# First sample's set-up of a hypergraph and attention kernel: adjacency in row blocks, weights after it, gather first

## Chip, cores and metric
One core of a Trainium2 chip. The time is that of the device for one call over all 16 samples, in microseconds, and the median of several runs stands for a kernel. TensorE (PE in the profile), VectorE (DVE), ScalarE (ACT), GpSimd (POOL) and SyncE (SP) run instruction streams of their own and meet only at semaphores; SP and ScalarE also issue the DMAs, each on a queue of its own.

## What is computed
For each of 16 samples, x is 512 nodes by 256 features and adj is 512 by 512. Two layers follow one another, each with its input added and a layer norm (over the 256 features, without scale) behind it:
```
def hypergraph_conv(x, adj, W, b):
    H = (adj != 0)                          # incidence, nodes by edges
    w = adj[:, 0, :]                        # edge weights: first row
    Dn = 1 / (H @ w);  Be = 1 / H.sum(axis=nodes)
    m = Be * (H.T @ (x @ W.T))              # gather to the edges
    return Dn * (H @ m) + b                 # scatter to the nodes
layer 0: h = layer_norm(relu(hypergraph_conv(x, adj, W1, b1))) * gamma + beta
         x = norm(x + hypergraph_conv(h, adj, W2, b2) + x)
layer 1: A = adj * exp(leaky_relu(scores of x));  T = A / row sums of A
         x = norm(x + relu(x @ Wk[0] + T @ x @ Wk[1] + T @ T @ x @ Wk[2] + biases))
```

## The kernel before
Everything is in float32. A tile of 512 nodes lies as four blocks of 128 rows on the 128 partitions, so adj_sb is 128 x (4 x 512). Operands of matmuls are split into a high part (rounded to the matrix engine's float32 format) and a low part (the rest), as inc is exact and needs no low part: a product over x is one with node_hi and one with node_lo.

Each engine's stream is written out by hand. It begins with a function layer0 that loads and prepares the weights and takes sample 0 through its first layer, and then come 16 bodies, one for each sample r: layer 1 of sample r beside layer 0 of sample r + 1. Before the bodies there is no other sample to work on; layer0 is the set-up.

What the set-up does before the change, by name and line:
- SP loads adj_sb in one DMA of 1 MB (load_adj, L341), x_sb (L347), then three columns gamma, beta, b1 in 4-byte elements (L357), rows of biases (L359 to L365) and the second adjacency. ScalarE issues the weights: W1 (L463), W2 (L464), Wk (L465), Wv (L466). W1 and W2 are put into the half of adjT that sample 0 doesn't use, so in the rows their names read adjT<-in_L_gnn_W_dram.
- VectorE makes inc from adj_sb (L743), node_hi (L745) and node_lo from x_sb (split_input), and w1_lo (w1_low).
- TensorE transposes adj_sb in 16 blocks into four PSUM banks (transpose_adj, L1076), then W1 (transpose_w1, L1033), then multiplies inc with node_hi and node_lo, 32 matmuls (gather1), then transposes W2 (transpose_w2, L1040), and scatters with 32 more (scatter1). Behind that come the column sums of the scaled W2 (sum_w2, L1048 and L1052), the transposes of the result (turn) and the product with W1 (hidden).
- ScalarE copies the transposed adjacency out of PSUM (copy_adjT, L595), the high part of W1 (split_w1, L471), and after Be the gathered edges (split_edges, L495), then W2 (copy_w2, L477).
- VectorE makes incT, the transposed incidence, from adjT (L754), two columns of edge_hi from its first entries (L756 and a subtraction), beta_wide (widen_beta, L677: it shares a buffer with X_pair), Be (L763, L765), edge_lo (L768), the scaled W2 (scale_w2, L688) and Dn (degrees).
- GpSimd doubles x and adds b2 (double_x, L404 and L407) once x and b2 have landed.

Lines with L667 are one helper of VectorE, a subtraction that makes a low part; L1063 is the one matmul of every product. PSUM has eight banks: gather1 and scatter1 write banks 0 to 3, W1's transposes banks 4 and 5, W2's bank 6 and 7, and the first adjacency's transposes banks 6, 7, 0 and 1, so gather1 has to wait until adjT is copied.

## Time and profile before
| | |
|---|---|
| median of 3 runs | 880.23 us (879.8 to 884.06) |
| the profiled execution | 882.47 us |
| its span, first to last instruction | 880.7 us |
| TensorE busy | 844.6 us, 96% |
| VectorE busy | 670.1 us, 76% |
| ScalarE busy | 491.5 us, 56% |
| GpSimd busy | 223.1 us, 25% |
| chain that ended last | PE 83%, DVE 5%, ACT 5%, issue 3%, POOL 2%, DMA 1% |

The span is what the trace shows; the time of the run is a little longer, as starting and ending the program lie outside. Busy shares are averages over the whole span: here the set-up is some 5% of it, and behaves in another way than the 16 bodies. The chain is followed back from the last instruction to what released each step. The granted clock is printed as 1.00 for the first microseconds, before its first record, so TensorE's pace there is read from the matmuls' durations.

### The profile page before, as it was taken

The page shows a single profiled execution, that of the slowest core. Times are in us where ns is not written, and L with a number is a line of the kernel's source. Part 1 is how long each engine was busy: PE and PEld are TensorE (multiplying, and loading weights), DVE is VectorE, ACT ScalarE, POOL GpSimd, SP SyncE. Part 2 cuts the span into 40 slices and gives each one's busy share as a digit, 9 for nine tenths or more (in the row PEclk, how much of TensorE's full clock was granted, in tenths as well). Part 3 has the DMA queues.
Part 4 walks back from the last instruction along what each step waited for, and adds up shares of the span by engine and source line. Part 5 has one row for each costly group of instructions (what it writes and reads, how often), then busy time and mean ns, then how long its engine had stood idle before and what let it go on. Part 6 is the DMA issues. An engine that isn't in the chain of part 4 may idle for free.

```text
span 880.7 us, 16205 instructions
## 1 busy us (share of the span) xinstructions
PE 844.6 (96%) x6240; PEld 798.7 (91%) x6240; DVE 670.1 (76%) x1656; ACT 491.5 (56%) x1048; POOL 223.1 (25%) x203
## 2 busy tenths in 40 slices
PE   5879999999999999999999999999999999999985
PEld 5768999989999899999989999998999999899974
DVE  5875877878788786877878687787868778787774
ACT  3527537393673838467283745728375472936542
POOL 2412233321223332122332113233221323212201
PEclk9999999999999999999999999999999999999998
DMA  8011011103011110301111030111202011010001
GB/s 277 5 48 25 12 38 49 50 1 96 1 49 49 48 49 1 96 2 49 48 49 49 1 97 1 49 49 31 67 1 90 8 49 49 14 35 1 25 1 48
DMA packets 29869, 37.61 MB, mean 43 GB/s; under 512 B 2656, under 2 KB 21216, under 8 KB 29792
## 3 DMA queue, kind: packets, MB, share of 16 engines
q1 hardware_dynamic: 27936, 34.48, 12.7%
q10 hardware_dynamic: 1856, 2.10, 0.7%
q8 instruction: 49, 0.80, 0.4%
q14 instruction: 28, 0.23, 0.1%
HBM read 28.19 MB, written 8.39 MB: 42 GB/s over the span
## 4 chain that ended last, share of the span: by engine, by line
PE 83%; DVE 5%; ACT 5%; issue 3%; POOL 2%; DMA 1%; ACTq 0%; SPq 0%; POOLq 0%; DVEq 0%
PE ps L1063 75%; PE ps L1076 3%; PE ps L1135 2%; PE ps L1106 1%; POOL square_sum L423 1%; PE ps L1160 1%; DMA x_sb<-in_x_dram 1%; ACT square L579 1%; ACT expo L534 1%; PE ps L1181 1%; ACT att_hi L545 1%; ACT expo L539 1%; ACT hid_hi L566 0%; ACT hid L568 0%; POOL rstd L432 0%
## 5 line engine op out<-in xcount | busy, mean ns | idle before, releaser
L495 ACT ACTIVATE edge_hi<-ps,Be 128x256 fp32r<-128x256 f32 x128 | 51.7, 471 | 159.8 <-DVE Be L765 147.2
L432 POOL TENSOR_TENSOR rstd<-var_eps,minus_half 128x4 f32<-128x4 f32 x16 | 30.4, 1902 | 254.4 <-DVE var_eps L840 254.4
L667 DVE TENSOR_TENSOR att_lo<-expo,att_hi 128x512 fp32r<-128x512 f32 x64 | 73.6, 1189 | 21.6 <-ACT att_hi L545 21.6
L1063 PE MATMUL ps<-edge_hi,incT 128*128 128x256 f32 (+1 forms) x512 | 86.0, 290 | 3.2 <-DVE edge_lo L768 2.4
L1063 PE MATMUL ps<-node_hi,inc 128*128 128x256 f32 (+1 forms) x512 | 83.7, 285 | 1.7 <-ACT node_hi L584 1.7
L1063 PE MATMUL ps<-node_lo,inc 128*128 128x256 f32 x512 | 82.4, 283 | 0.0
L1063 PE MATMUL ps<-edge_lo,incT 128*128 128x256 f32 x512 | 82.2, 282 | 0.0
L1063 PEld LDWEIGHTS ps<-edge_hi,incT 128*128 128x128 f32 x512 | 70.6, 191 | 4.4 <-issue 2.8
L1063 PEld LDWEIGHTS ps<-node_hi,inc 128*128 128x128 f32 x512 | 70.7, 191 | 2.5 <-ACT node_hi L584 2.5
L1063 PEld LDWEIGHTS ps<-node_lo,inc 128*128 128x128 f32 x512 | 70.7, 191 | 0.4
L1063 PEld LDWEIGHTS ps<-edge_lo,incT 128*128 128x128 f32 x512 | 70.4, 190 | 0.7 <-DVE edge_lo L776 0.4
L412 POOL TENSOR_TENSOR rstd<-var_eps,minus_half 128x4 f32<-128x4 f32 x16 | 21.6, 1351 | 192.6 <-DVE var_eps L840 192.6
L1063 PE MATMUL ps<-wk_hi,XT_hi 128*128 128x260 f32 (+1 forms) x256 | 67.1, 343 | 1.0 <-DVE XT_lo L667 1.0
L1063 PE MATMUL ps<-wk_lo,XT_hi 128*128 128x260 f32 (+1 forms) x256 | 66.4, 340 | 0.0
L1063 PE MATMUL ps<-wk_hi,XT_lo 128*128 128x260 f32 (+1 forms) x256 | 65.9, 339 | 0.0
L883 DVE TENSOR_TENSOR expo<-expo,adjT 128x512 f32<-128x512 f32 x64 | 42.6, 688 | 28.4 <-ACT expo L539 28.4
L667 DVE TENSOR_TENSOR hid_lo<-hid,hid_hi 128x512 fp32r<-128x512 f32 x64 | 45.1, 709 | 24.0 <-ACT hid L568 24.0
L520 ACT ACTIVATE mix<-ps,Dn 128x256 f32<-128x256 f32 x64 | 25.1, 475 | 62.9 <-DVE Dn L789 62.9
L423 POOL TENSOR_TENSOR square_sum<-square_sum,square 128x512 f32<-128x512 f32 x32 | 48.6, 1517 | 15.2 <-ACT square L579 12.9
L589 ACT ACTIVATE turn_hi<-z 128x256 fp32r<-128x256 f32 x64 | 25.5, 418 | 43.2 <-DVE z L903 43.2
L1063 PEld LDWEIGHTS ps<-wk_lo,XT_hi 128*128 128x128 f32 x256 | 43.6, 188 | 5.8
L1063 PEld LDWEIGHTS ps<-wk_hi,XT_lo 128*128 128x128 f32 x256 | 43.7, 188 | 5.6
(144 smaller groups left out, 2222.2 us busy)
## 6 DMA issues: line engine op xcount, KB each, us to landing
adj_sb<-in_adj_dram SPq DMA_DIRECT2D x16, 1024.0 KB, 5.2
x_sb<-in_x_dram SPq DMA_DIRECT2D x16, 512.0 KB, 5.0
out_dram<-out_sb SPq DMA_DIRECT2D x16, 512.0 KB, 3.2
adjT<-in_L_gnn_W_dram ACTq DMA_DIRECT2D x2, 512.0 KB, 8.4
X_pair<-in_L_gnn_Wk_dram ACTq DMA_DIRECT2D x1, 768.0 KB, 11.2
z<-in_L_gnn_Wv_dram ACTq DMA_DIRECT2D x1, 256.0 KB, 11.8
z<-in_L_gnn_aw_dram SPq DMA_DIRECT2D x1, 256.0 KB, 6.3
z<-in_L_gnn_bk_dram SPq DMA_DIRECT2D x2, 128.0 KB, 6.1
```

The lines of the kernel that those rows point to most:

```text
L412: eng.tensor_tensor(rstd1[:, :], var_eps1[:, :], minus_half[:, :], ALU.pow).then_inc(rstd1_ready, 1)
L423: eng.tensor_tensor(square_sum[:, :], square_sum[:, :], square[:, t % 2, :], ALU.add).then_inc(squares_added, 1)
L432: eng.tensor_tensor(rstd0[:, :], var_eps0[:, :], minus_half[:, :], ALU.pow).then_inc(rstd0_ready, 1)
L495: eng.activation(edge_hi[:, t, 0:D], src, ACT.Copy, scale=Be[:, t:t + 1]).then_inc(edge_hi_ready, 1)
L520: eng.activation(mix[:, t, :], ps[:, t, 0:D], ACT.Copy, scale=Dn[:, t:t + 1]).then_inc(mix_scaled, 1)
L534: eng.activation(expo[:, j, :], ps[:, SI_BANK, :], ACT.Prelu, bias=bias_j[:, j:j + 1], alpha=SLOPE).then_inc(leaky_ready, 1)
L589: eng.activation(turn_hi[:, t * D:(t + 1) * D], z1[:, t, :], ACT.Copy).then_inc(hop_hi_ready, 1)
L667: eng.tensor_tensor(dst, src, high.bitcast(f32), ALU.subtract).then_inc(done, 1)
L883: eng.tensor_tensor(expo[:, j, :], expo[:, j, :], adjT[:, r % 2, j, :], ALU.mult).then_inc(att_ready, 1)
L1063: last = eng.matmul(dst[:, 0:width], stationary, moving, start=(n == 0), stop=(n == len(terms) - 1))
L1076: last = eng.transpose(ps[:, banks[t], tile(c)], adj_sb[:, c, tile(t)], ident[:, :])
L1135: last = eng.matmul(ps[:, SQ_BANK, SQ_COL + t:SQ_COL + t + 1], square_sum[:, tile(t)], ones_col[:, :], start=True, stop=True)
```

## The change
All of it concerns the first sample's set-up. SP loads the first adjacency in four DMAs, one for each block of 128 rows, each with its own semaphore. ScalarE waits for the last of these before it asks for W1, W2, Wk and Wv. VectorE makes inc block by block. TensorE transposes each block as it lands, into banks 6, 7, 4 and 5 in place of 6, 7, 0 and 1, and so the gather needs no longer wait until adjT is copied; W1's transposes, which write banks 4 and 5, come after the gather and wait for those copies. VectorE and ScalarE do the edges before the parts of W1. GpSimd waits for the first four edge_lo tiles before it doubles x.
```diff
@@ -174,6 +174,7 @@
 
         ps = ctx.enter_context(nc.psum_tensor("ps", [P, 8, 512], f32))
         T_BANKS = [6, 7, 0, 1]
+        T0_BANKS = [6, 7, 4, 5]
         T1_BANKS = [0, 1, 2, 3]
         XT_BANKS = [4, 5]
         TURN_BANKS = [0, 1]
@@ -199,6 +200,8 @@
 
 
         adj_loaded = sem("adj_loaded")
+
+        adj0_loaded = [sem(f"adj0_loaded{c}") for c in range(NT)]
         x_loaded = sem("x_loaded")
         out_stored = sem("out_stored")
 
@@ -351,7 +354,8 @@
                 eng.dma_start(out[r].rearrange("(t p) d -> p t d", p=P), out_sb[:, :, :]).then_inc(out_stored, 16)
 
             def layer0():
-                load_adj(0)
+                for c in range(NT):
+                    eng.dma_start(adj_sb[:, c, :], adj[0, c * P:(c + 1) * P, :]).then_inc(adj0_loaded[c], 16)
                 load_x(0)
                 for col, v in ((gamma_col, gamma), (beta_col, beta), (b1_col, b1)):
                     eng.dma_start(col[:, :], v.rearrange("(t p) -> p t", p=P),
@@ -434,6 +438,7 @@
             def layer0():
                 eng.wait_ge(powers_ready, 1)
                 eng.wait_ge(b2_loaded, 16)
+                eng.wait_ge(edge_lo_ready, NT)
                 double_x(0)
                 for n, (k, hi, lo, c0) in enumerate(hops):
                     eng.wait_ge(wk_hi_ready, n + 1)
@@ -460,6 +465,8 @@
 
         @block.scalar
         def _(eng):
+
+            eng.wait_ge(adj0_loaded[NT - 1], 16)
             eng.dma_start(w1_raw, W1.rearrange("(t p) d -> p t d", p=P)).then_inc(w1_loaded, 16)
             eng.dma_start(w2_raw, W2.rearrange("(t p) h -> p t h", p=P)).then_inc(w2_loaded, 16)
             eng.dma_start(wk_raw[:, 0:K * DT, :], Wk.rearrange("k (t p) o -> p (k t) o", p=P)).then_inc(wk_loaded, 16)
@@ -595,9 +602,9 @@
                     eng.activation(adjT[:, s % 2, t, :], ps[:, banks[t], :], ACT.Copy).then_inc(adjT_ready, 1)
 
             def layer0():
-                copy_adjT(0)
+                copy_adjT(0, T0_BANKS)
+                split_edges(0, 0)
                 split_w1()
-                split_edges(0, 0)
                 copy_w2()
                 scale_mix(0)
                 split_turn(0)
@@ -738,9 +745,15 @@
 
             def split_input(s):
 
-                eng.wait_ge(adj_loaded, 16 * (s + 1))
+                wait(eng, adj_loaded, 16 * s)
                 wait(eng, gather2_psum, 2 * s)
-                eng.tensor_scalar(inc[:, :, :], adj_sb[:, :, :], 0.0, None, ALU.not_equal).then_inc(inc_ready, 1)
+                if s == 0:
+                    for c in range(NT):
+                        eng.wait_ge(adj0_loaded[c], 16)
+                        last = eng.tensor_scalar(inc[:, c, :], adj_sb[:, c, :], 0.0, None, ALU.not_equal)
+                    last.then_inc(inc_ready, 1)
+                else:
+                    eng.tensor_scalar(inc[:, :, :], adj_sb[:, :, :], 0.0, None, ALU.not_equal).then_inc(inc_ready, 1)
                 eng.wait_ge(x_loaded, 16 * (s + 1))
                 eng.tensor_copy(node_hi[:, :, 0:D], x_sb[:, :, :]).then_inc(x_hi_ready, 1)
                 eng.wait_ge(x_hi_ready, s + 1)
@@ -938,10 +951,10 @@
 
             def layer0():
                 split_input(0)
+                transpose_incidence(0)
+                edges(0)
                 w1_low()
-                transpose_incidence(0)
                 widen_beta()
-                edges(0)
                 scale_w2()
                 degrees(0)
                 centre_w2()
@@ -1067,8 +1080,16 @@
             def tile(t):
                 return slice(t * P, (t + 1) * P)
 
+            def transpose_first_adj():
+                for c in range(NT):
+                    eng.wait_ge(adj0_loaded[c], 16)
+                    for t in range(NT):
+                        last = eng.transpose(ps[:, T0_BANKS[t], tile(c)], adj_sb[:, c, tile(t)], ident[:, :])
+                        if c == NT - 1:
+                            last.then_inc(adjT_psum, 1)
+
             def transpose_adj(s, banks=T_BANKS):
-                eng.wait_ge(adj_loaded, 16 * (s + 1))
+                wait(eng, adj_loaded, 16 * s)
                 for t in range(NT):
                     if t >= 2:
                         wait(eng, hop_ready, 4 * (s - 2) + t - 1)
@@ -1080,7 +1101,8 @@
 
                 eng.wait_ge(inc_ready, s + 1)
                 eng.wait_ge(x_hi_ready, s + 1)
-                eng.wait_ge(adjT_ready, 4 * (s + 1))
+                if s > 0:
+                    eng.wait_ge(adjT_ready, 4 * (s + 1))
                 wait(eng, hop_ready, 4 * (s - 1))
                 for t in range(NT):
                     product(ps[:, t, :], [(inc[:, c, tile(t)], node_hi[:, c, :]) for c in range(NT)]
@@ -1222,9 +1244,10 @@
             def layer0():
                 eng.wait_ge(ident_ready, 2)
                 eng.wait_ge(ones_ready, 4)
-                transpose_adj(0)
+                transpose_first_adj()
+                gather1(0)
+                eng.wait_ge(adjT_ready, NT)
                 transpose_w1()
-                gather1(0)
                 transpose_w2()
                 scatter1(0)
                 eng.wait_ge(w1_lo_ready, DT)
```
ScalarE at its start, before (the names with W are the weight loads, w_hi is W1's high part, w_plain_sb the copy of W2):
```order
L463 DMA adjT<-in_L_gnn_W_dram 128x4x256
L466 DMA z<-in_L_gnn_Wv_dram 128x2x256
L595 ACT_TABLE_LOAD
L595 ACTIVATE adjT<-ps 128x512 [waits adjT_psum] x4
L471 ACTIVATE w_hi<-ps 128x512 [waits w1T_psum] x2
L495 ACTIVATE edge_hi<-ps,Be 128x256 [waits Be_ready]
L477 ACTIVATE w_plain_sb<-ps 128x256 [waits w2T_psum] x4
```
and now:
```order
L470 DMA adjT<-in_L_gnn_W_dram 128x4x256 [waits adj0_loaded3]
L473 DMA z<-in_L_gnn_Wv_dram 128x2x256
L602 ACT_TABLE_LOAD
L602 ACTIVATE adjT<-ps 128x512 [waits adjT_psum] x4
L502 ACTIVATE edge_hi<-ps,Be 128x256 [waits Be_ready]
L478 ACTIVATE w_hi<-ps 128x512 [waits w1T_psum] x2
L484 ACTIVATE w_plain_sb<-ps 128x256 [waits w2T_psum] x4
```
The weight loads wait for the last block, and what stands behind them on this engine, the table load too, waits with them; the edges have moved ahead of W1's high part.

VectorE from the first comparison to W2's scaling, before (w_lo is W1's low part, the copy into X_pair is beta_wide, out_sb holds the scaled W2):
```order
L743 TENSOR_SCALAR inc<-adj_sb 128x2048 [waits adj_loaded]
L745 CAST node_hi<-x_sb 128x4x256 [waits x_loaded]
L667 TENSOR_TENSOR node_lo<-x_sb,node_hi 128x1024 [waits x_hi_ready]
L667 TENSOR_TENSOR w_lo<-ps,w_hi 128x512 [waits w1_hi_ready] x2
L754 TENSOR_SCALAR incT<-adjT 128x2048 [waits adjT_ready]
L756 CAST edge_hi<-adjT 128x4
L677 COPY X_pair<-beta_col 128x512 [waits cols_loaded]
L763 TENSOR_SCALAR nodes_of<-ps 128x4 [waits gather1_psum]
L768 SCALAR_TENSOR_TENSOR edge_lo<-ps,Be,edge_hi 128x256 [waits edge_hi_ready] x4
L688 TENSOR_SCALAR out_sb<-ps,gamma_col 128x256 [waits w2_plain_ready]
```
and now (two more comparisons lie between the first two rows):
```order
L753 TENSOR_SCALAR inc<-adj_sb 128x512 [waits adj0_loaded0]
L753 TENSOR_SCALAR inc<-adj_sb 128x512 [waits adj0_loaded3]
L758 CAST node_hi<-x_sb 128x4x256 [waits x_loaded]
L674 TENSOR_TENSOR node_lo<-x_sb,node_hi 128x1024 [waits x_hi_ready]
L767 TENSOR_SCALAR incT<-adjT 128x2048 [waits adjT_ready]
L769 CAST edge_hi<-adjT 128x4
L776 TENSOR_SCALAR nodes_of<-ps 128x4 [waits gather1_psum]
L781 SCALAR_TENSOR_TENSOR edge_lo<-ps,Be,edge_hi 128x256 [waits edge_hi_ready] x4
L674 TENSOR_TENSOR w_lo<-ps,w_hi 128x512 [waits w1_hi_ready] x2
L684 COPY X_pair<-beta_col 128x512 [waits cols_loaded]
L695 TENSOR_SCALAR out_sb<-ps,gamma_col 128x256 [waits w2_plain_ready]
```
W1's low part and beta_wide have moved behind the edges; nothing but the adjacency's transposed copy stands between node_lo and incT.

TensorE up to the first scatter, before:
```order
L1076 MATMUL ps<-ident,adj_sb 128x128 [waits adj_loaded,ones_ready,ident_ready]
L1033 MATMUL ps<-ident,adjT 128x128 [waits w1_loaded]
L1063 MATMUL ps<-node_hi,inc 128x258 [waits adjT_ready,x_hi_ready,inc_ready]
L1063 MATMUL ps<-node_lo,inc 128x256 [waits x_lo_ready]
L1040 MATMUL ps<-ident,adjT 128x128 [waits w2_loaded]
L1063 MATMUL ps<-edge_hi,incT 128x258 [waits edge_lo_ready,w_ready,incT_ready]
```
and now (blocks 1 and 2 lie between the first two rows):
```order
L1087 MATMUL ps<-ident,adj_sb 128x128 [waits adj0_loaded0,ones_ready,ident_ready]
L1087 MATMUL ps<-ident,adj_sb 128x128 [waits adj0_loaded3]
L1076 MATMUL ps<-node_hi,inc 128x258 [waits x_hi_ready,inc_ready]
L1076 MATMUL ps<-node_lo,inc 128x256 [waits x_lo_ready]
L1046 MATMUL ps<-ident,adjT 128x128 [waits w1_loaded,adjT_ready]
L1053 MATMUL ps<-ident,adjT 128x128 [waits w2_loaded]
L1076 MATMUL ps<-edge_hi,incT 128x258 [waits edge_lo_ready,w_ready,incT_ready]
```
Both weight transposes now lie between the gather and the scatter, and the wait for adjT has moved from the gather to W1.

## Rows read from the trace of the kernel before
**Rows 1.** The chain of waits from 0 to 60 us: start us, us, engine, tile, line
```profile
1.23 9.91 DMA x_sb<-in_x_dram
...
11.89 1.23 DVE node_lo L667
...
15.45 1.79 DVE edge_hi L756
...
18.41 0.19 DVE Be L765
...
19.76 4.32 PE ps L1063 x32
```
**Rows 2.** DMA queues from 3 to 7 us, q1 is SP's, q10 ScalarE's: packets, MB, share
```profile
q1 hardware_dynamic: 481, 0.94, 63.9%
q10 hardware_dynamic: 428, 0.44, 31.2%
```
**Rows 3.** Stretches: us, PE busy, granted clock (PEclk), DMA share, GB/s
```profile
1.00:4.00 3.00, 0.00 (x0) 1.00 0.62 110
4.00:7.00 3.00, 0.00 (x0) 1.00 1.06 392
```
**Rows 4.** Loads of tile adj_sb within the first 62 us
```profile
DMA to landing us min/median/max: 5.1/6.9/9.3
```
**Rows 5.** VectorE's line L756 over the whole run
```profile
L756 DVE CAST edge_hi<-adjT x16: 164/166/1865, 15.4 to 788.8; 128x4 fp32r<-128x4 f32 x16
```
**Rows 6.** Timeline of GpSimd, 0 to 26 us: start us, us, engine, line, operation
```profile
14.88 2.32 POOL L404 TENSOR_TENSOR resid<-x_sb 128x1024 f32<-128x1024 f32 x1 [13.22 <-DMA b_row<-in_L_gnn_b_dram]
```
**Rows 7.** Transfer rate from 56 to 63 us in 40 equal slices
```profile
GB/s 0 0 0 0 0 0 0 0 0 0 0 140 140 0 0 176 164 94 445 410 410 374 398 398 456 386 421 398 374 468 351 35 0 0 0 0 0 0 0 0
```
**Rows 8.** Timeline of SP's queue, 0 to 26 us
```profile
0.74 0.43 SPq L341 DMA_DIRECT2D adj_sb<-in_adj_dram  x1
...
10.82 0.80 SPq L363 DMA_DIRECT2D z<-in_L_gnn_bk_dram  x1
```
**Rows 9.** Timeline of VectorE, 0 to 26 us
```profile
14.23 1.22 DVE L754 TENSOR_SCALAR incT<-adjT 128x2048 fp32r<-128x2048 f32 x1
...
17.35 0.96 DVE L677 COPY X_pair<-beta_col 128x512 f32<-128x512 f32 x1
...
21.32 1.66 DVE L688 TENSOR_SCALAR out_sb<-ps,gamma_col 128x256 f32<-128x256 f32 x4 [0.53 <-ACT w_plain_sb L477]
```
**Rows 10.** Timeline of ScalarE, 0 to 26 us
```profile
2.37 2.44 ACTq L466 DMA_DIRECT2D z<-in_L_gnn_Wv_dram  x1
4.84 1.28 ACT L595 ACT_TABLE_LOAD   x1 [4.84 <-issue]
...
11.47 0.60 ACT L595 ACTIVATE adjT<-ps 128x512 f32<-128x512 f32 x1 [0.26 <-PE ps L1076]
...
18.62 1.57 ACT L495 ACTIVATE edge_hi<-ps,Be 128x256 fp32r<-128x256 f32 x4 [5.21 <-DVE Be L765]
```
**Rows 11.** Timeline of TensorE, 0 to 26 us
```profile
7.79 3.65 PE L1076 MATMUL ps<-ident,adj_sb 128*128 128x128 f32 x16 [7.79 <-DMA adj_sb<-in_adj_dram]
...
16.15 0.64 PE L1063 MATMUL ps<-node_lo,inc 128*128 128x256 f32 x4
16.62 1.04 PE L1040 MATMUL ps<-ident,adjT 128*128 128x128 f32 x8
...
23.92 1.89 PE L1048 MATMUL ps<-out_sb,expo 128*128 128x256 f32 x8
```
**Rows 12.** Page part 6, the loads of W1 and W2 on ScalarE's queue
```profile
adjT<-in_L_gnn_W_dram ACTq DMA_DIRECT2D x2, 512.0 KB, 8.4
```
**Rows 13.** Stretches, columns as in rows 3
```profile
63.00:65.80 2.80, 0.00 (x0) 1.00 0.00 0
49.90:53.30 3.40, 3.40 (x18) 0.51 0.00 0
67.00:70.40 3.40, 3.10 (x15) 0.52 0.40 63
```

## Prediction
> **What bounds the kernel now.** I read the chain of waits first. From the start to 60 us it does not run through TensorE alone, as it does in the sample loop behind, but hands over from engine to engine: the landing of the first x tile, VectorE's preparation of it, VectorE's tiny cast into edge_hi, Be, and only at 19.76 us the first scatter [rows 1]. Each step waits for the one in front, so a microsecond saved here has no other work to hide in, and nothing in the loop behind starts at a fixed time; it should reach the end. The view of DMA queues shows why x is late: between 3 and 7 us SP's queue (adjacency, x) moved 0.94 MB and ACT's (weights) 0.44 MB [rows 2], while the engines were full, 392 GB/s between 4 and 7 us [rows 3]. So about a third of the transfer rate went to weights that nobody needed yet. The adjacency landed 6.9 us after its issue at 0.74, at 7.64, against 5.1 for the same load on an idle queue [rows 4]; x landed at 11.14 [rows 1]. The third view, VectorE's cast on L756, shows 1865 ns once and 164 to 166 otherwise [rows 5]; the long one lies inside GpSimd's 2.32-us addition, from 14.88 to 17.20 [rows 6]. That is 1.7 us of pure wait on the chain.
>
> **The change, part by part.**
> *Weights held back.* The engines moved 110 GB/s over 1 to 4 us, 0.33 MB, then 392 [rows 3]. With SP's queue alone, the adjacency's remaining 0.72 MB takes 1.8 us, to 5.8. On the quiet load at 56.94 the last busy slice (7 us in 40) ends near 61.5 and the landing, 5.1 after the issue, follows 0.5 later [rows 4, 7], so I put the last block at 6.3. Its bounds: 5.84 (5.1 after 0.74) and 7.64 (no gain). Four issues instead of one cost SP 3 x 0.45 us [rows 8], and x is asked for at 2.6; data, not issues, is what x waits for, so I charge nothing. x, 0.52 MB at 392 GB/s, lands at 5.8 + 1.4 + 0.5 = 7.7, say 7.8, instead of 11.14.
> *inc in four pieces.* The comparison (1.22 us for the like one into incT [rows 9]) becomes four, each done while the next block is in flight; the last ends near 6.7, hidden under x. Its cover is 1.1 us; were that gone, it would cost at most the 1.2.
> *ACT.* This is the new wait. ACT now sleeps until 6.3 and then issues four DMAs, and its table load stands behind them, which before was over at 6.12, when ACT had nothing to do [rows 10]. The issue of Wv took 2.44 us in the start-up stretch; an issue of SP in running traffic took 0.80, the adjacency's 0.43 [rows 8, 10]. At 6.3 traffic runs, so I take 4 x 0.5 = 2.0; the bounds are 2.0 and 4.1 (from 0.73 to 4.81 before, the adjacency's issue beginning as late as W1's). Then 1.28 for the table and four copies of 0.60 [rows 10]: adjT is complete at 12.0, as late as before (12.07). PE's W1 transposes, which write the banks of these copies, now wait for them too.
> *Gather before W1's transposes.* VectorE needs 0.75 us from x's landing to node_lo's start, then 1.23 [rows 1]: 8.55 and 9.8. The gather starts at 8.6, waits for node_lo, and has 28 matmuls left at 9.8. Now the pace: the first 16 transposes took 3.65 us, 0.23 each, eight later ones 1.04, 0.13 [rows 11]; PE began at about half its later pace. At the later pace four of the gather's matmuls take 0.47 us [rows 11], so 28 end at 13.1; at the low pace, 0.12 x 0.23 / 0.13 = 0.21 each, at 15.7. PE's first work, near 4.4, is over 5 us back by then, and before, 16 transposes were enough for the pace to rise, so I take 13.6, near the fast end.
> *Order on VectorE.* incT starts at 12.0 (adjT) and takes 1.22 and two casts of 0.17 with no GpSimd beside it, to 13.55 [rows 5, 9]; the cast's 1.7 us of wait are gone, since GpSimd now waits for edge_lo. Gather and incT thus arrive together, and Be is done near 14.0. From Be's end to the scatter it took 1.16 us (18.60 to 19.76 [rows 1]), so VectorE would allow it at 15.2. PE, however, has both weight transposes to do first, 2 x 1.04 us from 13.7 [rows 11]: 15.8. W2 must have landed: asked for at 6.9, the median of 8.4 us of W1 and W2 [rows 12] makes 15.3, and its queue is shared with less. Scatter at 15.9 instead of 19.76, ending 4.32 later, at 20.2. That is 3.9 us.
> *What is late next.* W1's split has moved behind edge_hi on ACT: edge_hi from 14.05 to 15.6 (1.57), then two copies of about 0.6 as for adjT, to 16.8 [rows 10]; VectorE's w1_low follows it, to about 17.4. GpSimd's addition has moved as well, to edge_lo's end at 16.2, and lasts 2.32, to 18.5 [rows 6]. widen_beta is a copy between SBUF tiles as the cast was; beside GpSimd it took 0.96 us [rows 9]. I let it wait to 18.6 and add 0.3, which is a guess between 0.17 (the cast) and the 0.96: 18.9. Four W2 scalings of 1.66 us together [rows 9] end at 20.6, after the scatter. So the column sums of W2 start at 20.6 instead of 23.92 [rows 11], **3.3 us earlier**; of the 3.9 won, 0.6 is given back.
> The Trainium skill (SBUF — State Buffer, its notes on the port pair that VectorE and GpSimd share) says that a VectorE copy in a two-port mode and a GpSimd instruction exclude each other for the whole instruction, and to schedule whichever is off the critical path. By it the move of GpSimd shifts the block from the cast to widen_beta; were widen_beta free, the sum would be 3.7. The 1865-ns row agrees with the rule.
> *Queues moved past.* The column loads on SP are issued at most 1.35 us later; widen_beta, at 17.35 before [rows 9], asks for them at 17.4 again, so a loss is below 1.35, and I take none. x's second load waits for GpSimd's first addition, which ends 1.3 us later than before, and is not read before the second sample. Wk and Wv are first read after the turn of layer 0, past 24 us. Behind the waits added on PE and GpSimd nothing else is queued but what is counted here.
>
> From the column sums on, the same instructions follow in the same order with the same waits, so 3.3 us is the whole. The profiled execution took 882.47 us (span 880.7), 2.2 above the median of 880.23; it becomes 879.2, and the median **876.9 us**. A difference under about 0.5%, 4.4 us, can hardly be told from none here, and that is more than the forecast gain.
>
> **Rivals.**
> *ACT is held at the issues.* If the four take 4.1 us again, adjT is complete at 14.1, incT at 15.6, Be at 16.0, the scatter starts at 17.15, edge_lo ends at 18.2, GpSimd's block at 20.5, the scalings at 22.5: 1.4 us gained, 878.8. For it speaks Wv's 2.44 us at the same place of the same queue; against it the shorter issues of SP in running traffic [rows 8].
> *The blocks land no sooner.* If start-up and not the sharing bounds the adjacency, the last block lands at 7.64 as now: adjT 13.3, Be 15.3, scatter about 16.8, scalings 21.6, a gain of 2.3, 877.9. For it: only 110 GB/s from 1 to 4 us. Against it: the 0.44 MB in 4 us that were ACT's. The Trainium skill (DMA: Bandwidth & Descriptors, Rules for kernel authors) asks for at least 1 MiB in one DMA for the best rate, so it speaks against four blocks of 256 KB; no run here has shown such blocks yet.
> *TensorE stays at its low pace: slower than before.* Twice in the first 71 us the granted clock fell to half, 0.51 and 0.52 over 3.4 us (near 1.2 of its two levels, 1.2 and 2.4 GHz); ahead of the second, PE had stood from 63 to 65.8 [rows 13]. The changed PE has gaps at each block, before node_hi, before node_lo and before W1's transposes. If the low pace holds on through all of it, the gather ends at 15.7, the weight transposes (16 x 0.23) at 19.4, the scatter (32 x 0.21) at 26.1 instead of 24.08: 2.0 us slower, 882.2. The point from which it decides: a low pace past the first few of the scatter's matmuls. Against it: the gaps are mostly under 1 us, and before, the pace rose early.
> *More than forecast.* With the adjacency at 5.84 and x at 7.3, the gather ends at 12.7, PE's weight transposes at 14.8, the scatter at 19.2; if widen_beta is not held either, the sums start there, 4.7 us earlier. If one of the two spells of half clock, which cost up to 1.7 us each (half of 3.4), falls away as its place moves, it is 6.4 us, 873.8.
>
> **How the numbers follow.** Forecast 0.46, ACT held 0.20, blocks 0.13, low pace 0.07, more 0.14. The forecast's own range is 2.3 to 4.4 us, with a spell of half clock more or less, 1.7. The range reaches from 873.6, just past the better case, to 881.0, which takes in both small-gain cases with a spell added (878.8 + 1.7 = 880.5) and leaves out the low pace. Faster by over 0.5% is below 875.8: the better case and the edge of the forecast, 0.23. Slower by over 0.5% is above 884.6, only the low pace with more spells: 0.03. The rest, 0.74, is the same.
>
> **What would show it.** adj_sb's last landing near 6.3 and x's near 7.8; ACT's table load ending near 9.6 and adjT at 12; the cast into edge_hi at 0.17 us; the scatter's first matmul near 15.9; a long widen_beta, and W2's column sums near 20.6. Wrong would be a Wv issue of 2 us or more, matmuls of the gather 0.21 us apart to its end, a wait for W2 on PE, or a gain in the set-up that is missing at the end of the span.

## The result, and the profile after

The changed kernel takes 880.36 us (median of 22 runs, 878.95 to 882.19), the kernel before, run beside it, 882.09 (22 runs): a ratio of 0.9981, 95% interval 0.9973 to 0.9990, so 1.7 us faster, between 0.9 and 2.4. That is no change by the bound of 0.5%. The forecast was 3.3 us. The time itself lies in the range that went up to 881.0, but by luck: the forecast started from 880.23, a median of three runs, and that of 22 is 1.9 us longer. The profiled execution takes 879.76 us (span 878.0; before 882.47 and 880.7), but little of that pair's 2.7 us comes from the set-up, as the chain of waits of the changed kernel shows (start us, us, what):
```profile
2.59 6.67 DMA x_sb<-in_x_dram
9.29 0.70 DVE node_hi L758
10.13 6.73 PE ps L1076 x32
...
17.08 0.19 DVE Be L778
...
17.80 1.66 DVE edge_lo L781 x4
19.46 1.22 DVE w_lo L674 x2
20.67 1.20 DVE X_pair L684
21.88 1.58 DVE out_sb L695 x4
23.59 1.97 PE ps L1061 x8
```
The column sums of W2 (the last row) start at 23.59, against 23.92 [rows 11]: 0.33 us were won, not 3.3. Of the chain before [rows 1], the cast into edge_hi is gone; in its place stand a gather of 6.73 us and VectorE's three steps behind edge_lo. The stretches say when the loads ran and where the clock stood (the last three columns are the granted clock, the DMA share and GB/s, as in [rows 3]; ahead of them stands the busy time of all five engines):
```profile
4.00:7.00 3.00, 1.56 (x8) 1.16 (x6) 0.43 (x1) 0.00 (x0) 0.00 (x0) 1.00 0.98 277
7.00:10.00 3.00, 1.97 (x8) 1.57 (x8) 1.55 (x3) 0.00 (x0) 0.00 (x0) 1.00 0.58 108
49.90:53.30 3.40, 3.35 (x24) 2.75 (x23) 2.33 (x9) 1.68 (x4) 0.00 (x0) 1.00 0.00 0
63.60:67.00 3.40, 2.87 (x14) 2.88 (x15) 2.82 (x9) 2.55 (x6) 2.71 (x3) 0.52 0.00 0
```
With ScalarE's queue silent until 7.82 the loads did not keep the 392 GB/s of [rows 3]: 277 over 4 to 7 us, and 108 over 7 to 10, at a DMA share of 0.98 and 0.58. And only one spell of half clock is left of the two in [rows 13]; the stretch from 49.9 now runs at 1.00. Most of the profile pair's difference arises there and not in the set-up: SP stores the first sample's result at 143.72 us, against 146.10 before, and of these 2.4 us only 0.33 had been won by the column sums.

SP's queue in the changed kernel, from its timeline (start us, us):
```profile
2.59 0.43 SPq L350 DMA_DIRECT2D x_sb<-in_x_dram  x1
3.07 0.51 SPq L361 DMA_DIRECT2D gamma_col<-in_L_gnn_gamma_dram  x1
...
5.51 2.22 SPq L363 DMA_DIRECT2D b_row<-in_L_gnn_b_dram  x1
```
Nothing is asked for ahead of x but the adjacency (its last block at 2.12), and right behind it come the columns and the rows. ScalarE, timeline of the same kernel:
```profile
7.82 0.43 ACTq L470 DMA_DIRECT2D adjT<-in_L_gnn_W_dram  x1
...
8.84 0.94 ACTq L472 DMA_DIRECT2D X_pair<-in_L_gnn_Wk_dram  x1
9.81 1.77 ACTq L473 DMA_DIRECT2D z<-in_L_gnn_Wv_dram  x1
11.60 1.28 ACT L602 ACT_TABLE_LOAD   x1 [11.60 <-issue]
12.90 2.06 ACT L602 ACTIVATE adjT<-ps 128x512 f32<-128x512 f32 x4
```
ScalarE leaves its wait at 7.82, when the last block is there (forecast 6.3), and spends 3.76 us on four issues (forecast 2.0, bound 4.1). TensorE's gather, in the same view, and behind it VectorE and GpSimd around the widened beta:
```profile
10.13 1.20 PE L1076 MATMUL ps<-node_hi,inc 128*128 128x258 f32 x4 [1.00 <-DVE node_hi L758]
...
12.31 1.06 PE L1076 MATMUL ps<-node_hi,inc 128*128 128x258 f32 x4
...
15.73 0.64 PE L1076 MATMUL ps<-node_hi,inc 128*128 128x258 f32 x4
```
```profile
16.14 0.16 DVE L769 CAST edge_hi<-adjT 128x4 fp32r<-128x4 f32 x1
...
20.59 1.29 DVE L684 COPY X_pair<-beta_col 128x512 f32<-128x512 f32 x1
```
```profile
19.70 1.89 POOL L408 TENSOR_TENSOR resid<-x_sb 128x1024 f32<-128x1024 f32 x1 [18.04 <-DVE edge_lo L781]
```
The first six groups of four matmuls took 5.6 us; at the later pace a group takes 0.47 [rows 11]. The pace rose near 15.73. The cast takes 0.16 us, no longer the 1.865 of [rows 5], and the copy that widens beta ends at 21.88, with GpSimd's addition, at 21.59.

### The profile page after: what moved, and what is told of

Same layout as the page of the kernel before. It is cut to its first block, busy times and chain, and to the rows that moved or that the text cites. A ratio compares the mean times of both kernels' runs of the same rounds, so it can differ in the third digit from the quotient of the medians.

```text
span 878.0 us, 16213 instructions
## 1 busy us (share of the span) xinstructions
PE 845.4 (96%) x6240; PEld 798.5 (91%) x6240; DVE 669.3 (76%) x1659; ACT 491.5 (56%) x1048; POOL 222.5 (25%) x203
## 4 chain that ended last, share of the span: by engine, by line
PE 87%; DVE 5%; issue 3%; ACT 2%; POOL 1%; DMA 1%; SPq 0%; ACTq 0%; POOLq 0%; DVEq 0%
PE ps L1076 79%; PE ps L1097 3%; PE ps L1157 2%; PE ps L1182 2%; PE ps L1128 1%; DMA x_sb<-in_x_dram 1%; PE ps L1203 1%; ACT expo L541 1%; ACT square L586 0%; POOL square_sum L427 0%; POOL rstd L436 0%; ACT expo L546 0%; DVE hid_lo L674 0%; DVE X_pair L873 0%; ACT att_hi L552 0%
```

## Experiments

All times are medians beside the kernel before on the same chip. "Last block" and "x" are when VectorE starts on them, "sums" when the column sums of W2 start, all from the run's one profile. The changed kernel's two profiles (first two rows) differ by 0.6 us in each of these three, so a difference of that size in one profile need not come from the edit.

| run | us | before | ratio, 95% | last block | x | sums |
|---|---|---|---|---|---|---|
| changed | 880.36 | 882.09 | 0.9981, 0.9973 to 0.9990 | 7.82 | 9.29 | 23.59 |
| e13 changed, again | 880.27 | 881.68 | 0.9979, 0.9966 to 0.9992 | 7.18 | 8.68 | 22.97 |
| e1 ScalarE freed | 879.66 | 881.77 | 0.9977, 0.9963 to 0.9990 | 6.71 | 8.31 | 22.66 |
| e2 TensorE kept at work | 880.14 | 881.77 | 0.9978, 0.9965 to 0.9991 | 7.01 | 8.47 | 22.51 |
| e3 both | 878.99 | 881.77 | 0.9967, 0.9955 to 0.9980 | 7.13 | 8.61 | 20.99 |
| e4 one load | 880.27 | 881.77 | 0.9976, 0.9963 to 0.9989 | 6.42 | 8.29 | 23.59 |
| e5 addition later | 879.28 | 881.66 | 0.9962, 0.9948 to 0.9976 | 7.28 | 8.87 | 22.07 |
| e6 before, GpSimd's wait | 880.19 | 881.66 | 0.9975, 0.9964 to 0.9987 | 7.48 | 10.98 | 22.33 |
| e7 no hold | 883.04 | 881.66 | 1.0019, 1.0007 to 1.0031 | 8.98 | 11.83 | 26.35 |
| e8 W1, W2 at once | 879.60 | 881.66 | 0.9968, 0.9955 to 0.9981 | 8.70 | 10.55 | 22.09 |
| e9 x first | 880.02 | 882.04 | 0.9980, 0.9969 to 0.9991 | 6.83 | 8.20 | 22.09 |
| e10 all | 877.55 | 882.04 | 0.9957, 0.9939 to 0.9974 | 7.51 | 8.90 | 20.43 |
| e11 before, hold | 884.82 | 882.04 | 1.0041, 1.0025 to 1.0057 | 6.23 | 8.03 | 27.55 |
| e12 all, one load | 879.45 | 882.04 | 0.9969, 0.9956 to 0.9982 | 6.09 | 7.51 | 22.21 |
| e14 x first, addition later | 878.23 | 881.68 | 0.9958, 0.9943 to 0.9973 | 7.07 | 8.43 | 21.64 |

**Two paths that meet at Be (e1, e2, e3).** Be needs the gather (TensorE) and incT, for which adjT must be copied (ScalarE). e1 frees ScalarE: a copy of one column ahead of the wait brings the table load to the start, and Wk and Wv are asked for behind adjT's copies.
```
+ eng.wait_ge(ones_ready, 1)
+ eng.activation(square[:, 0, 0:1], ones_col[:, :], ACT.Copy)
  eng.wait_ge(adj0_loaded[NT - 1], 16)
...
- eng.dma_start(wk_raw...), eng.dma_start(wv_raw...)
...
  copy_adjT(0, T0_BANKS)
+ eng.dma_start(wk_raw...), eng.dma_start(wv_raw...)
```


> The changed kernel, with ScalarE's path cleared: its table load comes at once (one copy of a single column ahead of the wait), and Wk and Wv are asked for only behind adjT's copies. In the changed kernel adjT is complete at 14.96 us, the gather ends at 16.85, Be at 17.27, the first scatter at 18.43, W2's column sums at 23.59. Theory A (two paths meet at Be, ScalarE's and TensorE's low pace, and freeing one gains little): adjT at about 11.5, but the gather still at 16.6 to 16.9 and the column sums at 23.2 to 23.6, time within 0.5 us of the changed kernel. Rival B (ScalarE's issues and table load alone are the bound): Be near 14, column sums near 21.5, 2 us less.

e2 keeps TensorE at work with 22 transposes of the identity into a bank that the gather then overwrites.
```
+ busy(8)   # eng.transpose(ps[:, 0, 0:P], ident, ident), ahead of blocks 0 and 2
+ busy(6)   # between the last block and the gather
```


> The changed kernel, with TensorE kept at work while it waits: 22 transposes of the identity into a free bank (8 ahead of the first block, 8 ahead of the third, 6 ahead of the gather). Theory A: the pace rises before the gather, which then takes about 4.6 us in place of 6.7 and ends near 14.8; Be still waits for incT at 16.5, so the first scatter comes near 18.0 and the column sums near 23.2: 0.3 to 0.5 us gained. Rival C (TensorE's low pace alone is the bound): Be near 15.2, column sums near 21.7, 1.9 us less. If the pace does not rise with the added work, the gather's matmuls stay 0.21 us apart and nothing changes.

e3 is both.

> Both edits, ScalarE cleared and TensorE kept at work. Theory A: gather near 14.8, incT near 13, Be near 15.2, both weight transposes by 17, first scatter near 17, column sums near 21.4 to 21.8, held by beta_wide behind GpSimd's addition: about 2 us less than the changed kernel, much more than the sum of the two edits alone. Rival D (the landings of adjacency and x are the bound and neither path matters): under 0.5 us.

In e1 adjT is complete at 9.82, but the gather still ran at the low pace, to 15.91, and Be came at 16.33. In e2 the gather ran from 9.31 to 14.09 at the later pace, but ScalarE's copies ended at 14.35 and Be came at 16.18. That is about 1 us before the 17.26 of the changed kernel, but x was 0.8 to 1.0 us earlier too. Counted from the start on x, Be came after 7.97 us in the changed kernel, 8.02 in e1, 7.71 in e2 and 6.03 in e3 (at 14.64, with the sums at 20.99). The sums, at 22.66 and 22.51, came earlier than theory A had them by less than x did. So either edit alone brings at most 0.3 us, and both together 1.9: with one path freed, the other decides. e3 uncovers the next wait, the last steps of its chain:
```profile
7.60 8.64 DMA adjT<-in_L_gnn_W_dram
...
16.28 1.09 PE ps L1055 x8
17.37 3.78 PE ps L1078 x32
```
W2, asked for at 7.60, is there after 8.6 us, and TensorE has waited 0.63 us for W1 and 0.36 for W2: with the gather done early, holding the weights back begins to cost.

**Blocks or one load (e4).** The first adjacency in one load of 1 MB, all else as changed:
```
- for c in range(NT): eng.dma_start(adj_sb[:, c, :], adj[0, c*P:(c+1)*P, :]).then_inc(adj0_loaded[c], 16)
+ eng.dma_start(adj_sb, adj[0]).then_inc(adj0_loaded[0], 16)   # every wait on adj0_loaded[0]
```


> The changed kernel with the first adjacency in one DMA of 1 MB again, all else as changed (weights still wait for it). In the changed kernel the blocks land at 3.5, 4.17, 7.14 and 7.82, x at 9.26. Theory A (the start of the program bounds the loads, not their size and not the weights): the one load lands between 6.8 and 7.8, x near 9. Rival E (256 KB blocks are slow, and with the weights out of the way one load would do what was forecast): it lands near 6.0 to 6.3 and x near 7.8, and the weights are asked for 1.5 us earlier.

VectorE's comparison in e4, then the stretch from 4 to 7 us of e4 and of e14, which has four blocks:
```profile
6.42 1.43 DVE L752 TENSOR_SCALAR inc<-adj_sb 128x512 fp32r<-128x512 f32 x4 [5.46 <-DMA adj_sb<-in_adj_dram]
```
```profile
4.00:7.00 3.00, 0.47 (x3) 0.50 (x4) 0.58 (x2) 0.00 (x0) 0.00 (x0) 1.00 1.07 370
4.00:7.00 3.00, 2.39 (x11) 1.78 (x9) 0.85 (x2) 0.00 (x0) 0.00 (x0) 1.00 0.88 274
```
The one load landed at 6.42, near the forecast's 6.3 and sooner than any last block of four (6.71 to 8.98), though the columns were asked for right behind x here too. The Trainium skill (DMA: Bandwidth & Descriptors, Rules for kernel authors) asks for at least 1 MiB in one DMA for the best rate; the landings agree. All runs with the hold say the same: the three with one load (e4, e11, e12) moved 344 to 370 GB/s over 4 to 7 us and had it at 6.09 to 6.42, the nine with four blocks moved 248 to 295 and had the last at 6.71 to 7.82. Whether it is the size of a block or its being asked for later (the last at 2.12 us, the one load at 0.74) is not separated.

The end did not follow: ScalarE's issues then took 4.4 us, from 6.42 to 10.83, and TensorE waited 1.53 us for W1 and 0.54 for W2. e12, which is e10 (below) with the one load, had it at 6.09 but lost 1.9 us to e10, more than either of its two forecasts. TensorE in e12, from the second half of the adjacency's transposes:
```profile
7.87 1.92 PE L1087 MATMUL ps<-ident 128*128 128x128 f32 x8
9.58 1.91 PE L1095 MATMUL ps<-ident,adj_sb 128*128 128x128 f32 x8
11.29 1.19 PE L1087 MATMUL ps<-ident 128*128 128x128 f32 x6
12.23 0.72 PE L1078 MATMUL ps<-node_hi,inc 128*128 128x258 f32 x4
```
All 16 transposes of the adjacency come behind the load there, and 14 of the added transposes of the identity as well, at the low pace until about 12 us; x had been there at 7.51. So e12 does not say that four blocks are better: one load with all the added transposes ahead of it was not run.

**The hold itself (e7, e8, e11).** e7 takes ScalarE's wait out of the changed kernel, e11 puts it alone into the kernel before.
```
e7:  - eng.wait_ge(adj0_loaded[NT - 1], 16)    # ScalarE, ahead of the weight loads
e11: + eng.wait_ge(adj_loaded, 16)             # the same place of the kernel before
```


> The changed kernel without the hold: ScalarE asks for the weights at once, all else as changed. Theory (the hold moves as much as it saves: x comes earlier, but four DMA issues of 3.8 us, the table load and the weights' own landings come later): last block 7.6 to 8.2, x about 11, adjT at 10 in place of 15, gather from 11.9; column sums within 0.7 us of the changed kernel's 22.5 to 23.6. Rival (holding the weights back is what gained): sums 1.5 us later or more.

> The kernel before with one line more: ScalarE waits for the first adjacency (its one load of 1 MB) before it asks for W1, W2, Wk and Wv. All else stands as before, so TensorE still transposes W1 ahead of the gather. Taking this wait away from the changed kernel made it 2.7 us slower. If the wait is worth that by itself: x's first use comes at 8.3 to 9.3 in place of 11.16, the time falls by 1 us or more, to 880.7 or less. If it is worth it only together with the order that puts the gather ahead of W1's transposes: W1 lands at 14 to 16 and TensorE's gather, which stands behind its transposes, starts at 15 to 18 in place of 12.53; the time rises by 2 to 5 us, to 883.5 to 886.5. I expect the second.

My theory for e7 fell. Without the wait the blocks land at 3.98 to 8.98 and x at 11.83, later than in the kernel before (11.16); the gather, at the low pace again, runs from 12.67 to 19.60, and the kernel is slower than before. So in the changed kernel the wait is worth some 3 us (1.4 slower than the kernel before without it, 1.7 faster with it). Put alone into the kernel before, e11, it costs 2.8, though x came at 8.03, as TensorE's timeline shows:
```profile
6.34 3.65 PE L1077 MATMUL ps<-ident,adj_sb 128*128 128x128 f32 x16 [6.34 <-DMA adj_sb<-in_adj_dram]
15.25 1.97 PE L1034 MATMUL ps<-ident,adjT 128*128 128x128 f32 x8 [5.27 <-DMA adjT<-in_L_gnn_W_dram]
16.87 1.21 PE L1064 MATMUL ps<-node_hi,inc 128*128 128x258 f32 x4
```
TensorE stood 5.27 us for W1, whose transposes are ahead of the gather there. So here holding the weights back pays only together with the gather's place ahead of them. e8 asks for W1 and W2 at once and leaves the rest (as e10 below, but with the columns straight behind x):

> A version with what the runs so far point to: blocks and order of the change, W1 and W2 asked for at once and Wk and Wv only behind adjT's copies, table load at the start, TensorE kept at work, GpSimd's addition behind beta_wide. In the run with both paths cleared the first scatter stood at 17.13, held by W2's landing at 16.2, and the sums at 20.99. Theory (W1 and W2, 1 MB, cost x about 1.5 us but free the transposes): x near 10, gather from 10.9 to 15.2, both transposes by 17, scatter near 16.8 to 17.2, sums near 21.1, as fast as with both cleared (2.8 us under the kernel before) or a little faster. Rival (x lands as late as 11 as before): scatter near 18, sums near 22.3.

x came at 10.55, between the two forecasts, the sums at 22.09, near the rival's 22.3, and no wait for weights was left: the run lies between e7 and e10.

**GpSimd's place (e5, e6).** e5 lets GpSimd's addition wait for the widened beta; e6 is the kernel before with the change's one line for GpSimd.
```
e5: - eng.wait_ge(edge_lo_ready, NT)    + eng.wait_ge(beta_wide_ready, 1)
e6: + eng.wait_ge(edge_lo_ready, NT)    # ahead of double_x(0); the widened beta comes before the edges there
```


> The changed kernel, with GpSimd's first addition moved once more, behind beta_wide. In the changed kernel and in the first two variants beta_wide takes 1.29 us, ends when GpSimd's 1.89-us addition ends, and W2's column sums begin 0.85 us after the scatter is through. Theory (beta_wide is held by GpSimd): beta_wide takes about 0.3 us, VectorE's scalings are done before the scatter ends, and the sums follow the scatter without a gap: about 0.9 us less between the scatter's start and the sums (4.3 us in place of 5.16). Rival (0.96 to 1.29 is beta_wide's own length): still 1.0 to 1.3, no gain.

> The kernel before, with one line of the change: GpSimd waits for edge_lo before it doubles x. No blocks, no held weights, no new order. Theory (the cast's 1865 ns was GpSimd's lock and stood on the chain): the cast takes 0.17, Be is bound by the gather's end at 16.8 and comes at 17.2 in place of 18.6, the column sums at 22.5 in place of 23.9: 1.4 us gained, nearly all that the whole change gained (1.7). Rival (the chain has another wait as late behind the cast): under 0.5 us.

VectorE in e6, then in e5:
```profile
15.18 0.16 DVE L757 CAST edge_hi<-adjT 128x4 fp32r<-128x4 f32 x1
15.46 0.42 DVE L678 COPY X_pair<-beta_col 128x512 f32<-128x512 f32 x1
```
```profile
19.89 0.42 DVE L684 COPY X_pair<-beta_col 128x512 f32<-128x512 f32 x1
```
With GpSimd elsewhere the copy takes 0.42 us in both, the cast 0.16 or 0.17. So GpSimd's addition held it for 0.87 of the 1.29 us in the changed kernel. That agrees with the rule of the Trainium skill (SBUF — State Buffer, Who interferes with whom) that a copy or cast in a two-port mode and a GpSimd instruction shut each other out until the first is done. e6 is the plainest finding here: one line gains 1.5 us (0.9975), about as much as the whole change.

**What holds x up (e9), and everything together (e10, e12, e14).** e9 lets SP ask for the columns and rows only once x has landed.
```
  load_x(0)
+ eng.wait_ge(x_loaded, 16)
  for col, v in ((gamma_col, gamma), (beta_col, beta), (b1_col, b1)):
```


> The changed kernel with one wait more on SP: the columns gamma, beta, b1, the rows of biases and the second adjacency are asked for only once x has landed. The prediction put the last adjacency block at 6.3 us and x at 7.8, from a rate of 392 GB/s; in the changed kernel's trace they came at 7.8 and 9.3, with 277 GB/s over 4 to 7 us and 108 over 7 to 10, while 4-byte columns were asked for at 3.07 to 4.17. Theory A (the columns, asked for behind x on its own queue, hold up blocks and x): the last block lands at 6.3 to 6.8 and x at 7.5 to 8.0, ScalarE's issues and the gather start 1 us or more earlier, the sums of W2 start at 22.0 to 22.8 in place of 23.6, and the time falls by 0.8 to 1.5 us against the changed kernel (879.0 to 879.8 where the kernel before has 881.7). Rival (one queue alone does not fill the engines at start-up, whatever else is asked for): last block 7 to 7.8, x 8.9 to 9.3, time as the changed kernel's, 880.4.

ScalarE of e9:
```profile
6.83 0.42 ACTq L471 DMA_DIRECT2D adjT<-in_L_gnn_W_dram  x1
7.28 0.53 ACTq L472 DMA_DIRECT2D adjT<-in_L_gnn_W_dram  x1
7.84 0.49 ACTq L473 DMA_DIRECT2D X_pair<-in_L_gnn_Wk_dram  x1
8.36 0.57 ACTq L474 DMA_DIRECT2D z<-in_L_gnn_Wv_dram  x1
8.96 1.28 ACT L603 ACT_TABLE_LOAD   x1 [8.96 <-issue]
```
This is close to what the prediction had drawn for the change itself: four issues in 2.1 us, the last block at 6.83, x at 8.20, adjT at 12.32. The issues are the part that the edit explains. In e14, which has it too, the four took 2.1 us again, against 3.76 to 4.41 in the runs that have all four behind the wait and the columns straight behind x (changed, e13, e2, e5, e4). W1 and W2 landed 4.0 to 5.3 us after their issues in e9, e10, e12 and e14, against 7.4 to 10.4 in changed, e13 and e1 to e5.

The landings of the blocks and x, which theory A is about, do not show it. e9 is near A's bands (0.03 and 0.2 us outside), but with the same hold on the columns the last block came at 7.51 in e10 and 7.07 in e14, x at 8.90 and 8.43, and without it e1 had them at 6.71 and 8.31. By the time the rival is not excluded either: 880.02 is 2.0 us under the kernel before, where the changed kernel was 1.7 and 1.4 (e13) under it, and the intervals overlap.

> Everything found so far on the changed kernel: ScalarE's table load at the start, Wk and Wv asked for behind the copies of the transposed adjacency, 22 transposes of the identity that keep TensorE at work, GpSimd's addition behind the widened beta, and the columns and rows asked for once x has landed. With the first three alone the sums of W2 started at 20.99 and the median was 878.99 (ratio 0.9967). The theory of steps that hand over: the addition's block of 0.9 us ahead of the scalings goes, and x comes some 0.7 us earlier, so that the sums start at 19.4 to 20.2 unless W1 and W2, which land 7.6 and 8.6 us after they are asked for, hold TensorE longer; median 877.4 to 878.2. Rival (W1 and W2 decide): TensorE waits for W1 and W2 over 1.5 us together, the scatter starts at 16.8 or later, the sums follow it at 20.8 or later, median 878.7 to 879.0.

> The kernel with everything in it, but the first adjacency in one load of 1 MB instead of four blocks. In the changed kernel the one load landed at 6.42 against 6.7 to 7.8 for the last block, and gave nothing at the end, as other steps were later. With those out of the way: if the load's size matters, the landing is at 6.2 to 6.5, x at 7.6 to 8.2, and the time is 0.3 to 0.8 us under the four blocks' kernel that runs beside it. If the 16 transposes of the adjacency, which then begin 3 us later, set the end in its place, the gather starts at 9.0 or later and the time is the same or up to 0.5 us longer.

> The changed kernel with two waits edited: SP asks for the columns and rows once x has landed, and GpSimd's addition stands behind the widened beta in place of edge_lo. Alone, the first brought the sums of W2 from 23.59 to 22.09 and the time to 880.0, the second to 22.07 and 879.3. If the two add up, as steps that hand over should: sums at 20.9 to 21.5, time 878.2 to 879.0. If the columns now come too late for the widened beta, or TensorE's low pace at the gather sets the end whatever the rest does: sums at 21.8 or later, time 879.3 or more.

e10 (e3, e5 and e9 in one) is the fastest, 4.5 us under the kernel before, with its time in its theory's band and the sums at 20.43, 0.23 late of it and near the prediction's 20.6; TensorE waits for no weight and, from node_lo on, hardly stands until the sums (chain of waits):
```profile
9.62 1.23 DVE node_lo L677
...
10.90 3.61 PE ps L1079 x28
14.51 0.87 PE ps L1049 x8
15.38 0.87 PE ps L1056 x8
16.26 4.15 PE ps L1079 x32
...
20.43 1.97 PE ps L1064 x8
```
e14, the two wait edits alone on the changed kernel, is 3.4 us under the kernel before; e5 and e9 were 2.4 and 2.0. Its time is in the band for "they add up", its sums, at 21.64, 0.14 late of theirs, with the gather at the low pace until about 14.3.

**The changed kernel again (e13).**

> The changed kernel itself, on the same chip as the next one, with a second profile. In its first profile the set-up gained 0.3 us (the sums of W2 start at 23.59 against 23.92) and its runs 1.7. Over the thirteen kernels run so far the time's difference from the kernel before goes with the start of the sums in the profile, at 0.9 us each us, within 0.7. If the landings vary from execution to execution and the first profile showed late ones, the last block lands at 6.7 to 7.2, ScalarE's issues take under 3.5 us and the sums start at 22.3 to 23.2 this time; if that profile was usual, they start at 23.3 to 23.9 and what the runs gain beyond it comes from elsewhere. Time 880.0 to 880.6 either way, beside 881.8 for the kernel before.

This time the chain of waits went through ScalarE:
```profile
9.60 1.82 ACTq L473
11.45 1.28 ACT L602
12.75 2.08 ACT adjT L602 x4
14.85 1.23 DVE incT L767
```
The block was 0.64 us earlier, the gather's pace rose near 12.8 instead of 15.7, and the sums came at 22.97; ScalarE's issues took 4.24 us, so only the landings varied as the expectation had it. So the set-up gains some 0.3 to 1 us in the two executions seen (beside one of the kernel before), with now the one path last, now the other. This execution has both early spells of half clock, as the kernel before, and yet stores the first sample at 144.08, 2.0 us sooner; of that, 1.1 arose behind the column sums, and no run here says by what.

## Why the forecast missed

- **Sign and chain held.** Over the fifteen rows of the table and the kernel before, the time less that of the kernel before goes with the start of the sums, 0.92 us for each us by a straight line fitted to the sixteen, all within 0.75 us of it. The loop does not take the gain away: from the first sample's store to the fourteenth it is 674.6 us before, 674.3 in the changed kernel and 674.6 in e13. The gain was missing in the set-up. The cast's wait of 1.7 us did go, at once.
- **The step that failed is the landing of the blocks and x.** The prediction gave SP's queue alone the 392 GB/s that two queues together had moved [rows 2, 3], and charged nothing for asking in four pieces. It got 277 over 4 to 7 us (257 in e13), and the block 6.3 became 7.82 (7.18), x 7.8 became 9.29 (8.68). What goes with it is the cutting into four: one load, with the same hold, came at 6.09 to 6.42 in three runs, where the forecast had the last block. I had charged the columns and rows behind x only as late, never as traffic; they cost ScalarE's issues, but e10 and e14 do not let them stand as the cause of the late blocks. The rival "the blocks land no sooner" (0.13) was right, and of its two reasons the size of the blocks fits the one load's landing, while the start-up does not.
- **ScalarE's issues, mis-sized.** 2.0 us were taken, with 4.1 as the bound; 3.76 and 4.24 came. adjT was complete at 14.96 and 14.81, not 12.0. The rival "ACT is held at the issues" (1.4 us gained) came nearest to the 1.7 measured, but by luck as to the number: its sums start at 22.5, the measured ones at 23.59 and 22.97, and not all of the 1.7 us is the set-up's. In e9 and e14, where SP asked for the columns and rows only once x was there, the four took 2.1: their length goes with what the other queue has been asked for by then.
- **The gather's pace, mis-sized.** 13.6 was chosen near the fast end of 13.1 to 15.7, as 16 transposes had been enough before. Now the transposes came in four groups with gaps, and the gather kept the low pace until 15.7 (12.8 in e13): it ended at 16.85 and 15.19. That work in those gaps raises the pace, e2 shows: 4.8 us for the gather in place of 6.7. The slow end was the nearer one; that it turns the kernel slower than before, the rival's claim, did not come, as the pace rose before the scatter. Landing and mis-sized terms meet on both paths to Be: adjT came 3.0 us late and the gather's end 3.3 (2.8 and 1.6 in e13), of which the landing is 1.5 (0.9).
- **The widened beta held behind GpSimd:** this step held. It ended 0.3 us behind the addition, as forecast (21.88 and 21.59); the addition took 1.89 us, not 2.32.
- **Spells of half clock.** They were in the range as 1.7 us each, and their number differs between executions. Runs of the kernel before beside e1 to e14 at a mean granted clock of 0.991 took 881.42 to 881.68 us in the median of each of four groups (46 runs), the changed kernel at the same clock 880.59 and 880.38 (17 runs): 0.8 to 1.3 us. At 0.993 both take about 879.8 (before 879.55 to 880.09, 14 runs; changed 879.77 and 879.86, 12 runs). At 0.990 and under lay 34 of 101 runs before and 5 of 34 of the changed kernel. So at one clock the gain is 0.8 to 1.3 us, at the other none is seen, and the rest of the 1.7 us is fewer spells; how much of it is the set-up's is not settled closer than that. Why the changed kernel meets fewer stays open. e9 and e14, whose sums start 0.45 us apart, end 1.8 apart; at 0.991 it is 1.1 (6 and 3 runs), and 3 of e9's 12 runs lie at 0.990 or under, none of e14's 7.

## What to carry to other kernels

Free every path that ends at a join before counting a gain there, and for each path look at what its engine is made to do first: four DMA issues and a table load are work on the path once they stand behind a wait. When a load is to come first, ask whether cutting it gains more than the pieces lose in landing: here, with the weights held back, one load was there before the last of four in every run. When loads are held back, move their first use to match, and keep what is not needed yet off the other queue too, as here it lengthened the issues and landings of what was. Before a large re-ordering, try the one wait that the profile shows at full length: here GpSimd's line alone gave as much as the whole change.

## Hardware behaviour that I had not expected

- With one queue asking for four blocks of 256 KB, 248 to 295 GB/s were moved over 4 to 7 us, whether columns were asked for behind them or not; for one load of 1 MB 344 to 370; with two queues 392 before, and 393 and 394 with four blocks (e7, e8). In the runs with blocks and the hold the first two landed at 3.4 to 4.3 us, the third at 5.05 to 7.14.
- An issue on ScalarE takes 0.42 to 0.57 us in e9 and up to 1.77 for the same load in the changed kernel.
- W1 and W2, 512 KB each, took 7.7 and 8.7 us from issue to landing in the changed kernel, with one other queue in traffic, and 4.2 and 5.1 in e9; x, of the same size, took 4.7 in the median.
- The gather ran at the later pace from its first matmul in e2, e3, e8 and e10, where TensorE had transposed the identity since 1.5 us, and at the low pace for 6 of its 7 us in e7, where it had stood for 2.56 us ahead of it.
